# Three sub-layers on one core per batch row: another order of the query tiles from the maxima on, and another order of TensorE, ScalarE and VectorE around it

## What was changed

The query tiles come in the order 1, 0, 2, 3, so that the fourth feed-forward tile of the second pass (n = 7) is tile 3. Tiles n = 6 and 7 use the PSUM banks 0 to 3 that n = 4 and 5 use, and wait for their residuals. The transfer that writes the mask's rows into Q waits for all loads. VectorE takes the maxima of the gate and up weights in two parts, one for each transfer, and the down weights' scale and reciprocal before the gate and up weights' first rounding step. The key rows are copied once by ScalarE and twice more by GpSimd. Numbers of dummy matmuls change (6 to 4, 16 to 11, 16 to 13, and 16 new ones inside `fold`). The lists of ScalarE, VectorE and TensorE have other orders; the diff has them with one line of context.

```diff
-ORDER = [1, 0, 3, 2]
+ORDER = [1, 0, 2, 3]
 GROUPS = [(qt, kt) for qt in ORDER for kt in range(qt + 1)]
...
 LAST_GROUP = [max(u for u, g in enumerate(GROUPS) if g[0] == qt) for qt in ORDER]
-ST_WIDE = range(4 * HG, 7 * HG)
+ST_WIDE = range(4 * HG, 6 * HG)
 PR_SLOTS = 3
...
-WARM_X = [6, 0, 0, 0, 0, 0, 3, 10]
-WARM_H = [16, 0, 0, 0, 0, 0, 4, 8]
+WARM_X = [4, 0, 0, 0, 0, 0, 3, 10]
+WARM_H = [11, 0, 0, 0, 0, 0, 4, 8]
...
-            return (0, 2, 4, 6, 0, 2, 6, 4)[n]
+            return (0, 2, 4, 6, 0, 2, 0, 2)[n]
...
-        last_hT_ps = PS[:, 3, P:IPAD]
+        last_hT_ps = PS[:, 4, P:IPAD]
...
         s_x, s_wgu, s_wdn, s_wa, s_out = sem("x_loaded"), sem("w_gate_up_loaded"), sem("w_down_loaded"), sem("attn_weights_loaded"), sem("stored")
+        s_wgr = sem("w_gate_up_rest_loaded")
         s_guard = sem("least_magnitudes_set")
...
         s_kTp, s_k = sem("kT_psum"), sem("k_rows_ready")
+        s_kd = sem("diagonal_key_rows_ready")
         s_plp, s_pl = sem("q_rows_psum"), sem("q_rows_ready")
...
             sp.dma_start(W[:, 0:whole].rearrange("p (t k) -> p t k", k=C), w_gate_up[0:whole, :].rearrange("(t p) k -> p t k", p=P)).then_inc(s_wgu, 16)
-            sp.dma_start(W[0:2 * I - whole, whole:whole + C], w_gate_up[whole:2 * I, :]).then_inc(s_wgu, 16)
+            sp.dma_start(W[0:2 * I - whole, whole:whole + C], w_gate_up[whole:2 * I, :]).then_inc(s_wgr, 16)
             sp.dma_start(W[:, 2 * IPAD:2 * IPAD + I], w_down).then_inc(s_wdn, 16)
...
             sp.wait_ge(s_mrow, 1)
+            sp.wait_ge(s_wa, 16 * 4)
+            sp.wait_ge(s_x, 16)
             sp.dma_start(Q[0:MASKROWS, :, :], mask_row[:, :].unsqueeze(1).to_broadcast([MASKROWS, HEADS, T])).then_inc(s_qmask, 16)
...
                                     pattern=[[-1, P]], channel_multiplier=1).then_inc(s_const, 1)
-            for g in range(1, len(LN_GROUPS)):
+
+            def diagonal_keys(p):
+                pool.wait_ge(s_rstd, 3)
+                pool.wait_ge(s_k, p + 1)
+                keys = K[TERM0:MAX0, :, p * PAIR:(p + 1) * PAIR]
+                nc.gpsimd.tensor_copy(keys[:, 1:3, :], keys[:, 0, :].unsqueeze(1).to_broadcast([MAX0 - TERM0, 2, PAIR])).then_inc(s_kd, 1)
+                pool.wait_ge(s_kd, p + 1)
+
+            roots(1)
+            roots(2)
+            diagonal_keys(0)
+            diagonal_keys(1)
+            for g in range(3, len(LN_GROUPS)):
                 roots(g)
...
                     act.wait_ge(s_pads, 1)
-                terms = kT_ps(p)[TERM0:MAX0, :].unsqueeze(1).to_broadcast([MAX0 - TERM0, 3, PAIR])
-                nc.scalar.copy(K[TERM0:MAX0, :, p * PAIR:(p + 1) * PAIR], terms).then_inc(s_k, 1)
+                nc.scalar.copy(K[TERM0:MAX0, 0, p * PAIR:(p + 1) * PAIR], kT_ps(p)[TERM0:MAX0, :]).then_inc(s_k, 1)
...
             copy_xT(3)
-            copy_down()
             silus(2)
+            silus(3)
             magnitudes_h(0)
             magnitudes_h(1)
-            silus(3)
+            copy_down()
             copy_hT(0)
...
             attn_xT(0)
-            copy_hT(2)
             q_part1(0)
-            copy_hT(3)
             q_part1(1)
             q_part2(0)
+            copy_hT(2)
             q_part2(1)
+            copy_hT(3)
             k_rows(0)
...
             exps(5)
+            copy_pv(2)
             exps(6)
             copy_xT(4)
+            copy_yT(2)
             exps(7, range(2))
...
             exps(7, range(2, HG))
-            copy_pv(2)
             copy_xT(5)
...
             magnitudes_h(4)
-            copy_yT(2)
             exps(8, range(2, HG))
...
             magnitudes_h(5)
+            copy_hT(4)
             copy_pv(3)
-            copy_hT(4)
-            copy_hT(5)
             copy_yT(3)
             nc.scalar.activation(spare[:, :], half[:, 0:1], ACT.Silu)
+            copy_hT(5)
             copy_xT(6)
...
             copy_xT(7)
+            silus(7)
             magnitudes_h(6)
-            silus(7)
-            copy_hT(6)
             magnitudes_h(7)
             magnitudes_h(8)
+            copy_hT(6)
             act.wait_ge(s_hTp, 2 * QT)
...
             dve.wait_ge(s_guard, 1)
-            dve.wait_ge(s_wgu, 32)
-            quantize_w("amax", 0)
+            dve.wait_ge(s_wgu, 16)
+            whole = GU_TILES * P
+            nc.vector.tensor_reduce(w_amax[:, 0:whole // BLK], blk(W[:, 0:whole]), AX.X, ALU.max, apply_absolute_value=True)
+            dve.wait_ge(s_wgr, 16)
+            nc.vector.tensor_reduce(w_amax[:, whole // BLK:2 * IPAD // BLK], blk(W[:, whole:2 * IPAD]), AX.X, ALU.max,
+                                    apply_absolute_value=True).then_inc(s_ws["amax"], 1)
             dve.wait_ge(s_x, 16)
...
             quantize_w("amax", 1)
+            quantize_w("scale", 1)
+            quantize_w("rec", 1)
             quantize_w("add", 0)
-            quantize_w("scale", 1)
             quantize_w("take", 0)
-            quantize_w("rec", 1)
             quantize_x("amax", 0)
...
             x_hat(5)
-            side_by_side(("x", 2, ("take", "back")), ("x", 3, ("amax", "rec", "norm", "abs", "add", "take", "back")))
+            quantize_x("take", 2)
+            quantize_x("amax", 3)
+            quantize_x("back", 2)
+            y_normalize(2)
+            for step in ("rec", "norm", "abs", "add"):
+                quantize_x(step, 3)
+            attn_residual(2)
+            quantize_x("take", 3)
+            dve.wait_ge(s_attn, 3)
+            statistics(5)
+            quantize_x("back", 3)
+            moments(5)
             gate_sigmoid(4)
+            variance(5)
             up_gate_sigmoid(4)
-            heads_of(("amax", 4), ("rec", 4), ("norm", 4))
-            y_normalize(2)
+            quantize_h("amax", 4)
+            x_hat(6)
+            heads_of(("rec", 4), ("norm", 4))
+            quantize_x("amax", 4)
             gate_sigmoid(5)
             up_gate_sigmoid(5)
-            heads_of(("amax", 5), ("add", 4))
-            attn_residual(2)
-            heads_of(("take", 4))
-            dve.wait_ge(s_attn, 3)
-            statistics(5)
-            heads_of(("rec", 5))
-            moments(5)
-            heads_of(("norm", 5))
-            variance(5)
-            heads_of(("back", 4))
-            x_hat(6)
-            heads_of(("add", 5))
-            quantize_x("amax", 4)
-            heads_of(("take", 5))
-            heads_of(("back", 5))
-            quantize_x("rec", 4)
+            heads_of(("add", 4), ("amax", 5), ("take", 4), ("rec", 5), ("back", 4), ("norm", 5))
+            for step in ("rec", "norm", "abs"):
+                quantize_x(step, 4)
+            quantize_h("add", 5)
+            quantize_x("add", 4)
+            quantize_h("take", 5)
             y_normalize(3)
-            for step in ("norm", "abs", "add"):
-                quantize_x(step, 4)
+            quantize_x("take", 4)
+            quantize_h("back", 5)
+            quantize_x("back", 4)
+            ffn_residual(4)
             attn_residual(3)
-            quantize_x("take", 4)
             dve.wait_ge(s_attn, 4)
...
             moments(6)
-            quantize_x("back", 4)
             variance(6)
-            ffn_residual(4)
+            ffn_residual(5)
             x_hat(7)
-            side_by_side(("x", 5, ("amax", "rec", "norm")))
-            ffn_residual(5)
-            quantize_x("abs", 5)
+            side_by_side(("x", 5, ("amax", "rec", "norm", "abs", "add", "take", "back")))
             gate_up(6)
-            side_by_side(("x", 5, ("add", "take", "back")), ("h", 6, ("amax", "rec", "norm", "add", "take")))
-            quantize_h("back", 6)
+            heads_of(("amax", 6), ("rec", 6), ("norm", 6))
             gate_up(7)
             gate_up(8)
-            side_by_side(("h", 7, ("amax", "rec", "norm")), ("h", 8, ("amax", "rec", "norm")))
+            side_by_side(("h", 6, ("add", "take")), ("h", 7, ("amax", "rec", "norm")), ("h", 8, ("amax", "rec", "norm")))
+            quantize_h("back", 6)
             side_by_side(("h", 7, ("add", "take", "back")), ("h", 8, ("add", "take", "back")))
...
                     pe.wait_ge(s_n2, QT)
-                elif n == 6:
-                    pe.wait_ge(s_pvc, QT)
-                elif n == 7:
-                    pe.wait_ge(s_attn, QT)
+                elif n >= 6:
+                    pe.wait_ge(s_res, n - 1)
                 keep_warm(ffn_bank(n), WARM_X[n])
...
                     elif at == 0:
-                        pe.wait_ge(s_k, UNITS)
+                        pe.wait_ge(s_kd, UNITS)
                         pe.wait_ge(s_v, UNITS)
...
                 nc.tensor.transpose(PS[0:LAT, 4, 0:C], wcd[:, :], ident[:, :]).then_inc(s_fold, 1)
+                keep_warm(0, 16)
                 pe.wait_ge(s_folded, 1)
...
             downs(1)
-            keep_warm(0, 16)
+            keep_warm(0, 13)
             attn_x_transposed(0)
+            queries_keys_values(0)
             h_transposed(2)
             h_transposed(3)
```

(41 more changed lines are left out.)

## The program it belongs to

```python
def fp4_quant_dequant(x):                        # blocks of 16 along the last dim
    xb = x.reshape(shape[:-1] + (shape[-1] // 16, 16))
    scale = jnp.maximum(jnp.max(jnp.abs(xb), axis=-1, keepdims=True) / 6.0, 1e-12)
    xn = xb / scale
    q = _GRID[jnp.searchsorted(_MID, jnp.abs(xn))] * jnp.sign(xn) * scale
    return q.reshape(shape)                      # _GRID = 0, .5, 1, 1.5, 2, 3, 4, 6
def fp4_linear(x, w):
    return jnp.einsum('bsk,nk->bsn', fp4_quant_dequant(x), fp4_quant_dequant(w))
def ffn(x, w_gate, w_up, w_down):                # 128 -> 352 -> 128
    h = silu(fp4_linear(x, w_gate)) * fp4_linear(x, w_up)
    return fp4_linear(h, w_down)
def attn(x, Wc_down, Wq_up, Wkv_up, Wc_proj):    # 16 heads of 8, one shared key and value head
    latent = x @ Wc_down
    q = (latent @ Wq_up).reshape(Bsz, Tlen, 16, 8)
    k, v = split(latent @ Wkv_up)
    att = softmax(where(causal, einsum('bthd,bsd->bhts', q, k) / sqrt(8), -inf))
    return einsum('bhts,bsd->bthd', att, v).reshape(Bsz, Tlen, 128) @ Wc_proj
x = x + 0.5 * ffn(layernorm(x), w_gate, w_up, w_down)
x = x + attn(layernorm(x), Wc_down, Wq_up, Wkv_up, Wc_proj)
x = x + 0.5 * ffn(layernorm(x), w_gate, w_up, w_down)
```

## Baseline

| | before |
|---|---|
| median of 3 runs | 121.61 us (121.31 to 121.81) |
| the profiled execution's own time | 121.95 us |
| its span on the slowest core (core 7) | 120.1 us |
| spans of the 8 cores | 117.5 to 120.1 us |
| TensorE matmuls busy | 95.1 us (79%) |
| VectorE busy | 89.4 us (74%) |
| ScalarE busy | 61.3 us (51%) |
| chain that ended last | PE 53%, DVE 15%, issue 13%, ACT 8%, DMA 6% |

### Its profile

How to read it: one execution, slowest core, us unless ns; L and a number is a source line. 1 busy time by engine, 2 the same in 40 slices (tenths; PEclk the granted TensorE clock), 3 DMA queues, 4 the chain that set the end, 5 groups by cost and what they waited for, 6 DMA issues and landing times.

```text
span 120.1 us, 2348 instructions; the slowest of 8 cores (117.5 to 120.1 us)
## 1 busy us (share of the span) xinstructions
PE 95.1 (79%) x597; PEld 51.3 (43%) x597; DVE 89.4 (74%) x256; ACT 61.3 (51%) x129; POOL 13.9 (12%) x29
## 2 busy tenths in 40 slices
PE   0295199887998769977589999897898987988792
PEld 0031144553573655755256536333334314644451
DVE  4049897794998376989886897797867787686960
ACT  3100723526172658597396914576787774522330
POOL 6605950000002002000000000010200020100000
PEclk9999855999999999999999999999999999999999
DMA  1899200000000000000000000000000000010001
GB/s 23 212 198 180 49 0 3 0 0 0 0 3 0 5 0 3 0 5 1 3 1 5 0 0 3 0 8 0 6 0 0 0 5 0 0 31 15 0 9 35
DMA packets 3739, 2.41 MB, mean 20 GB/s; under 512 B 656, under 2 KB 3728, under 8 KB 3728
## 3 DMA queue, kind: packets, MB, share of 16 engines
q1 hardware_dynamic: 3200, 2.02, 8.5%
q10 hardware_dynamic: 528, 0.26, 0.9%
HBM read 0.94 MB, written 0.26 MB: 10 GB/s over the span
## 4 chain that ended last, share of the span: by engine, by line
PE 53%; DVE 15%; issue 13%; ACT 8%; DMA 6%; SPq 1%; POOL 1%; DVEq 1%; ACTq 0%; POOLq 0%
PE PS L939 9%; PE PS L1089 7%; DMA w_raw<-w_gate_up 5%; PE PS L962 5%; DVE nmax L721 4%; PE PS L1073 4%; PE PS L963 4%; PE PS L1077 3%; PE PS L1049 3%; PE PS L1010 2%; PE PS L978 2%; ACT PR L439 2%; PE PS L1111 1%; PE PS L1102 1%; PE PS L1047 1%
## 5 line engine op out<-in xcount | busy, mean ns | idle before, releaser
L939 PE MATMUL PS<-ident_bf 128*128 128x512 bf16 x85 | 25.1, 443 | 6.0 <-POOL ident_bf L339 5.3
L721 DVE TENSOR_REDUCE nmax<-PS 128x1 f32<-128x512 f32 (+3 forms) x44 | 25.7, 634 | 4.6 <-PE PS L1049 3.2
L439 ACT ACTIVATE PR<-PS 128x512 f32<-128x512 f32 x40 | 21.8, 598 | 9.0 <-PE PS L1073 6.7
L939 PEld LDWEIGHTS PS<-ident_bf 128*128 128x128 bf16 x85 | 8.9, 109 | 17.0 <-issue 11.3
L324 POOL TENSOR_TENSOR rstd<-var,minus_half 128x1 f32<-128x1 f32 (+2 forms) x7 | 5.0, 709 | 89.8 <-DVE var L573 89.8
L1089 PE MATMUL PS<-PR,V 128*32 128x512 f32 x80 | 10.5, 604 | 0.0
L423 ACT CAST Q<-PS 48x512 bf16<-48x512 f32 x16 | 8.9, 583 | 1.0 <-PE PS L1010 0.8
L1049 PE MATMUL PS<-K,Q 112*128 112x384 bf16 (+1 forms) x32 | 8.8, 297 | 0.0
L1073 PE MATMUL PS<-Q,K 114*128 114x512 bf16 x24 | 7.6, 378 | 1.3 <-DMA Q<-n_part 0.8
L962 PE MATMUL PS<-wT,xqT 128*128 128x352 f32 x16 | 6.4, 483 | 1.9 <-ACT xqT L391 1.8
L1048 PE MATMUL PS<-K,Q 112*128 112x128 bf16 x32 | 7.0, 220 | 0.0
(11 more groups left out here) (134 smaller groups left out, 170.8 us busy)
## 6 DMA issues: line engine op xcount, KB each, us to landing
Q<-mask_row SPq DMA_DIRECT2D x1, 1024.0 KB, 9.4
w_raw<-w_gate_up SPq DMA_DIRECT2D x1, 320.0 KB, 4.8
X<-x ACTq DMA_DIRECT2D x1, 256.0 KB, 6.2
out<-X SPq DMA_DIRECT2D x4, 64.0 KB, 1.6
w_raw<-w_down SPq DMA_DIRECT2D x1, 176.0 KB, 6.6
Q<-n_part SPq DMA_DIRECT2D x8, 4.0 KB, 1.7
wproj<-wc_proj SPq DMA_DIRECT2D x1, 64.0 KB, 5.7
w_raw<-w_gate_up SPq DMA_DIRECT2D x1, 32.0 KB, 6.1
```

Source lines behind the costliest of these rows:

```text
L439: nc.scalar.activation(PR[:, u % PR_SLOTS, hg, :], PS[:, st_bank(at), :], ACT.Exp, scale=SCALE).then_inc(s_exp, 1)
L721: nc.vector.tensor_reduce(nmax[:, qt, h0:h0 + heads], scores, AX.X, ALU.max, negate=True).then_inc(s_smr, 1)
L939: nc.tensor.matmul(PS[:, bank, :].rearrange("p (n c) -> p n c", c=P), ident_bf[:, :], ident_bf[:, :].unsqueeze(1).to_broadcast([P, 4, P]), ...
```

## Timing with the edit

The kernel now needs 11.8% more time.

The changed kernel took 135.73 us (median; 135.55 to 137.97), the kernel before 121.46 us in the same comparison: a ratio of 1.1184, 95% interval 1.1157 to 1.121. It is slower by 14.3 us. The profiled execution took 135.72 us, its span is 133.4 us on core 1, and all eight cores lie between 131.4 and 133.4 us (before 117.5 to 120.1), so no single core makes the difference. The mean granted clock of TensorE was 0.971 to 0.985 over the cores before and is 0.923 to 0.959 after.

The account below looks back on a forecast made before the run. Bound before the maxima by loads, then a VectorE chain; after them by TensorE and, in the tail, one chain through all engines. Gains 3.3 us, losses 2.0 us: -1.3 us, so 120.3 us, range 117.6 to 122.2 us.

Parts of the forecast that it names:

- Early gains of 3.3 us: Start and first feed-forward, before the maxima: 2.1 us at the start, about 0.9 us from SiLUs, perhaps 0.3 us from queries.
- a split reduction: At the start, most of VectorE's first reduction runs before the second weight transfer lands: about 0.7 us gained.
- a filled wait: At the start, VectorE's 0.51 us wait for the magnitudes is filled with the down weights' scales.
- fewer dummies: Before the first tile, four dummy matmuls instead of six and an unbroken TensorE save up to 0.9 us more.
- SiLUs ahead of a copy: First feed-forward: SiLUs no longer stand behind the down weights' copy (VectorE idled 1.61 us); about 0.9 us gets through.
- queries ahead of two transposes: Before the maxima, with a shorter key copy: may give 0.3 us, as the third placement must wait for a later residual.
- The wait for the last maxima, +0.7 us: Tile 3's scores need the last maxima at once; earlier exponentials and fewer small waits give part back: 0.7 us lost.
- The copy behind the table load, +0.8 us: Tail: the sixth down projection's copy follows the 1.28 us table load, the next tile's transposes follow that: about 0.8 us lost.
- Rounding steps behind the last gates, +0.5 us: Tail: three quantization steps of the seventh tile, 0.53 us each, move behind the last gates, less filled waits: 0.5 us lost.
- The rival named: Loads land no earlier: early gains 1.5 us, stall costs 1.5 us, tail 1.3 us, 122.9 us; slower was given 0.20.

## Afterwards

### Why the prediction was wrong

The forecast was 120.3 us, a gain of 1.3 us; the kernel took 135.73 us, 14.3 us more than before. The main cause is that the change put two waits onto the path at places where the engines' lists leave nothing else to do, and that TensorE's clock fell to half behind both. The larger one by a run of its own: the seventh feed-forward tile's last three rounding steps moved behind the last gate products; with those steps put back, and ScalarE's magnitudes and copy for them, the kernel took 132.14 us, 4.6 us less by the ratios, and the stretch from the last gates to the end fell from 14.4 to 10.1 us, its length before. The other: with tile 3 last, its scores wait for the last maxima; with that wait taken away, by giving tile 3 the maxima of tile 2, with which its output is not the reference's, the kernel took 133.73 us, 3.3 us less by the ratios, and the stretch behind the last maxima fell from 23.9 to 19.4 us in six of eight cores (17.6 before). The two make 7.9 of the 14.3 us if they add, and no run took both away at once.

- **Early gains of 3.3 us.** The forecast had a split reduction, a filled wait, fewer dummies, SiLUs ahead of a copy and queries ahead of two transposes gain this. With these kept, and the tile order and everything from the maxima on put back, the kernel took 121.86 us, ratio 1.0011 (0.9977 to 1.0045): the sum of these terms was wrong by all of it. Splitting the reduction did help: the first token statistics start at 6.9 us on average over the cores after, 7.6 before. But filling a wait of 0.51 us ahead of a rounding step gained nothing, since the first tile's last quantization step started 11.4 us behind those statistics instead of 10.9. Fewer dummies did not bring the first transposes forward by the 0.9 us given: TensorE waited 1.62 us for the tile instead. The wait of 1.61 us for a SiLU went away, and the first query remainder came 1.0 us earlier behind the statistics. But the third placement now follows a down product and a wait for its residual, as the prediction had feared, and the first row of maxima stood 46.0 us behind the statistics in both kernels. Where the clock fell between 18 and 24 us, it cost 1.2 us more.
- **The wait for the last maxima, +0.7 us.** The mechanism was right: TensorE idled 2.57 us for that transfer, where the forecast had 2.3 us of issue and landing. The size was not: the stretch grew by 6.3 us. The forecast let earlier exponentials pay most of the wait, and took the engine's speed behind it for granted. Twelve dummies in the wait kept the clock at 1.0 and took 2.1 us off the stretch; taking the wait away took off another 2.4 us. The last 1.8 us are idle time as well: with the wait gone and the clock up, TensorE idled 4.1 us of the stretch instead of 2.1, for ScalarE and VectorE, and the longest of these waits was 1.16 us for a copy ahead of gate products that had stood behind other work before. That the new order of the lists makes these waits is argued from the trace; no run changed it alone.
- **The copy behind the table load, +0.8 us.** The forecast let the copy for the sixth down product follow a table load of 1.28 us, and the next tile follow the copy. This held. Where the clock stayed up, the seventh tile's gates came 4.1 us behind the projection instead of 3.1, 1.0 us more; where it fell, 5.1 us. The Trainium skill, "ScalarE: Activation LUTs", section "What ACT_TABLE_LOAD costs", measures about 1283 ns for the load; the trace agrees with 1.28 us. That section of the Trainium skill adds a drain of about 1380 ns. In the trace nothing of that length stands ahead of the load or behind it: the load starts as the copy ahead of it ends, and the next copy starts 1.40 us behind the load's start, with a 0.20 us operation between.
- **Rounding steps behind the last gates, +0.5 us.** This step failed most. The 0.5 us counted VectorE's added work, and that was right: from the start of the eighth tile's gates to its rounded values it took 6.34 us instead of 5.87. What TensorE does with the result was put at nothing. The lists are in order: the seventh tile's transposes, its down product and eight dummies stand ahead of the eighth tile's transposes. Before, they filled a wait; delayed, they became it, and the eighth tile's values lay ready for 4.0 us instead of 0.1. Without the dummies alone the stretch fell from 14.4 to 12.4 us.
- **Left out altogether:** the stretch between the first and the last maxima grew from 28.3 to 29.9 us, and to 30.6 us in the four cores whose clock fell between 54 and 60 us. In the profiled cores VectorE idled 6.4 us ahead of its reductions instead of 4.6. With the tile order and everything from the maxima on put back it was 28.3 again; whether the order of the tiles or of the lists does it was not tried.

The rival named, a stall of 1.5 us and a tail of 1.3 us for 122.9 us, had the right two places and sizes far too small, for the same reason.

TensorE's clock runs through all of this: in the changed kernel's profiled core it went to 0.50 behind 2.57 us of idleness, again at 111 us, behind waits of 0.69, 0.29 and 1.10 us in a row, and again behind 2.69 us. With dummies in the first of these waits the clock stayed at 1.0 there in all eight cores. The Trainium skill, "TensorE: Matmul & The Clock Gate", section "What's actually happening", says that "the default state is throttled, and activity releases the throttle". The traces agree.

### What to carry to other kernels

When a step is moved later on one engine, look at what stands between its result and the next critical operation on the in-order engine that takes it: work and dummies that filled a wait before become the wait. When tiles are reordered, ask which tile's transfer had been covered by another tile's work. Price a new idle stretch on TensorE with the clock behind it, by rows at either level, and set dummies only where the input of the work behind them surely comes later than they end.

### What the runs showed of the hardware that was not expected

A gap in TensorE of 2.57 us was followed by 6.8 us at half clock in most cores, and twelve dummies there removed it in eight of eight cores. Falls elsewhere came and went between the cores of one run: between 18 and 24 us in four of eight cores with only the early part changed, and behind the last maxima in two of eight cores even with their wait taken away, one of them the slowest core of that run. The transfer of one row of maxima, 1.70 us in the first tile, took 2.27 us in the last; in all eight cores of the changed kernel the last row's transfer was at least 0.5 us longer than those of the tiles before, and no run shows why.
